# A new order of all engines' work in a fused Mamba-2, cross-attention and FFN block, with nine more filler matmuls

### What does this kernel compute?

```python
# x [4, 1024, 256]; context [4, 77, 256]; 16 heads of 16 channels, state 64
def mamba2(inp):                                   # first layer
    logA = einsum(W_logA, x) + b_logA
    XBC  = silu(einsum(W_XBC, x) + b_XBC)          # X 16, B 64, C 64 per head
    cum  = cumsum(logA, axis=time)
    A_ss = where(causal, exp(cum_i - cum_j), 0)
    Y    = einsum(A_ss * einsum(C, B), X)
    return ((einsum(W_gate, x) + b_gate) * Y) @ W_out.T + b_out
x = layernorm(x + mamba2(x))
x = layernorm(x + cross_attention(x, context, mask))   # softmax over 77
x = layernorm(x + relu(x @ W1 + b1) @ W2 + b2)         # 256 -> 1024 -> 256
```

### Which lines change?

The lists of TensorE, ScalarE, VectorE and GpSimd are put in another order, and most of TensorE's calls take other banks. SyncE's list and all functions stay as they are, so the same operations run on the same data. The only operations added are fills: they stand at nine places with 21 matmuls in all (12 at the head) instead of five places with 12 (8 at the head). The hunk of TensorE is shown in full, of the others the first part.

```diff
--- before.py
+++ after.py
@@ -559,116 +559,120 @@
                     last = eng.matmul(bk[0:S, 0:D], ctxT[:, i, :], kvw[:, i, D:2 * D], start=i == 0, stop=i == 1)
                 last.then_inc(v_mm, 1)
 
-            fill(0, 8)
+            fill(0, 12)
             tok(4, 0, 2)
             fill(4, 1)
             tok(0, 4, 6)
-            fill(0, 1)
+            fill(0, 2)
             tok(1, 0, 2)
             fill(4, 1)
+            tok(2, 4, 6)
+            bc(0, 0, 0, 2)
             cum(0, 4)
-            tok(2, 0, 6)
-            bc(0, 0, 2, 4)
-            keys(0)
-            tok(3, 6, 2)
-            tok(5, 0, 4)
-            gate(0, 6)
-            values(7)
-            gate(1, 6)
-            tok(6, 0, 2)
-            bc(0, 1, 4, 6)
-            cum(1, 0)
-            cum(2, 1)
-            tok(7, 2, 4)
-            ecum(0, 0)
-            suffix(6)
-            diff(0, 0, 2)
-            diff(0, 1, 4)
-            bc(1, 0, 0, 6)
-            gmat(0, 0, 2)
-            pre_state(4)
+            gate(0, 5)
+            tok(3, 0, 6)
+            fill(4, 1)
+            tok(5, 2, 4)
+            fill(0, 1)
+            gate(1, 0)
+            tok(6, 6, 2)
+            bc(0, 1, 0, 4)
+            cum(1, 6)
+            suffix(7)
+            tok(7, 0, 2)
+            keys(4)
+            diff(0, 0, 0)
+            values(5)
+            ecum(0, 6)
+            cum(2, 7)
+            gmat(0, 0, 0)
+            diff(0, 1, 2)
+            bc(1, 0, 4, 6)
+            pre_state(2)
+            gmat(0, 1, 0)
+            state_turn(0, 2)
+            cum(3, 3)
+            diff(1, 0, 4)
+            state_in(0, 6)
+            y(0, 7)
+            inter(0, 6)
+            state_turn(1, 0)
+            diff(1, 1, 2)
+            diff(2, 0, 4)
+            bc(1, 1, 0, 6)
+            gmat(1, 0, 2)
+            out_proj(0, 4)
+            fill(5, 1)
             ecum(1, 5)
-            cum(3, 0)
-            gmat(0, 1, 2)
-            diff(1, 0, 6)
-            state_turn(0, 4)
-            diff(1, 1, 0)
-            state_in(0, 5)
-            inter(0, 2)
-            y(0, 3)
-            gmat(1, 0, 4)
-            state_turn(1, 0)
-            gmat(1, 1, 6)
-            diff(2, 0, 0)
-            bc(1, 1, 2, 4)
+            state_in(1, 2)
+            gmat(1, 1, 0)
+            gmat(2, 0, 6)
+            inter(1, 3)
             diff(2, 1, 0)
-            inter(1, 6)
-            y(1, 7)
-            out_proj(0, 6)
-            ecum(2, 7)
-            out_proj(1, 2)
-            gmat(2, 0, 3)
-            state_in(1, 2)
-            diff(3, 0, 5)
-            gmat(2, 1, 0)
+            ecum(2, 4)
             state_turn(2, 2)
-            x1_turn(0, 5)
-            gmat(3, 0, 6)
-            x1_turn(1, 3)
-            query(0, 2)
-            inter(2, 0)
+            y(1, 3)
+            inter(2, 2)
+            gmat(2, 1, 4)
+            out_proj(1, 3)
+            x1_turn(0, 0)
+            diff(3, 0, 6)
+            diff(3, 1, 2)
+            state_in(2, 0)
+            ecum(3, 1)
+            query(0, 6)
             y(2, 1)
-            state_in(2, 0)
-            score_max(0, 2)
+            x1_turn(1, 0)
+            score_max(0, 4)
             query(1, 0)
+            gmat(3, 0, 2)
+            score_max(1, 4)
+            state_turn(3, 0)
             out_proj(2, 1)
             mx_turn(0, 0)
-            diff(3, 1, 2)
-            score_max(1, 4)
-            state_turn(3, 0)
-            ecum(3, 1)
             gmat(3, 1, 2)
             score(0, 4)
-            mx_turn(1, 0)
-            x1_turn(2, 1)
-            inter(3, 2)
+            inter(3, 0)
+            mx_turn(1, 1)
+            fill(2, 1)
+            x1_turn(2, 2)
             y(3, 3)
             query(2, 0)
-            score(1, 4)
-            out_proj(3, 0)
-            pv(0, 1)
+            out_proj(3, 1)
+            score(1, 2)
+            pv(0, 0)
+            x1_turn(3, 1)
             score_max(2, 2)
-            x1_turn(3, 0)
-            pv(1, 6)
-            mx_turn(2, 7)
-            query(3, 0)
-            attn_proj(0, 7)
-            score_max(3, 0)
-            score(2, 4)
-            attn_proj(1, 0)
-            mx_turn(3, 1)
-            fill(2, 1)
-            score(3, 0)
-            x2_turn(0, 4)
-            pv(2, 5)
-            x2_turn(1, 6)
-            pv(3, 7)
-            attn_proj(2, 5)
-            ffn1(0, 0, 0)
-            attn_proj(3, 2)
+            pv(1, 1)
+            query(3, 2)
+            mx_turn(2, 0)
+            attn_proj(0, 3)
+            score_max(3, 4)
+            score(2, 0)
+            attn_proj(1, 4)
+            mx_turn(3, 5)
+            fill(6, 1)
+            score(3, 4)
+            x2_turn(0, 0)
+            pv(2, 1)
+            x2_turn(1, 2)
+            pv(3, 3)
+            attn_proj(2, 0)
+            ffn1(0, 0, 1)
+            attn_proj(3, 0)
             ffn1(0, 1, 6)
-            x2_turn(2, 2)
             ffn1(0, 2, 4)
-            x2_turn(3, 3)
-            ffn1(0, 3, 0)
-            ffn1(1, 0, 2)
-            ffn1(1, 1, 6)
-            ffn1(1, 2, 0)
-            ffn2(0, 4)
-            ffn1(1, 3, 2)
-            ffn2(1, 0)
-            ffn2(2, 1)
-            ffn2(3, 0)
+            x2_turn(2, 0)
+            x2_turn(3, 1)
+            ffn1(0, 3, 2)
+            ffn1(1, 0, 0)
+            ffn1(1, 1, 4)
+            ffn1(1, 2, 6)
+            ffn1(1, 3, 0)
+            ffn2(0, 2)
+            ffn2(1, 3)
+            ffn2(2, 0)
+            ffn2(3, 1)
 
         @block.scalar
         def _(eng):
@@ -799,83 +803,83 @@
             tok(0, 0)
             tok(0, 1)
             tok(1, 0)
-            cum_hi(0)
             tok(1, 1)
             tok(2, 0)
             tok(2, 1)
             bc(0, 0, 0)
+            cum_hi(0)
             bc(0, 0, 1)
             tok(3, 0)
             tok(3, 1)
             tok(5, 0)
             tok(5, 1)
-            w1_hi()
             tok(6, 0)
             tok(6, 1)
             bc(0, 1, 0)
+            bc(0, 1, 1)
             cum_hi(1)
-            bc(0, 1, 1)
             tok(7, 0)
-            cum_hi(2)
             tok(7, 1)
             exp_table()
-            ecum(0)
             decay_pre()
             exp_diff(0, 0)
+            ecum(0)
+            cum_hi(2)
             exp_diff(0, 1)
             silu_table()
             bc(1, 0, 0)
             bc(1, 0, 1)
+            state_turn(0)
             cum_hi(3)
             exp_table()
-            ecum(1)
-            state_turn(0)
             exp_diff(1, 0)
+            state_turn(1)
             exp_diff(1, 1)
-            state_turn(1)
             exp_diff(2, 0)
             silu_table()
             bc(1, 1, 0)
             bc(1, 1, 1)
             exp_table()
+            ecum(1)
+            ecum(2)
+            state_turn(2)
             exp_diff(2, 1)
-            ecum(2)
+            w1_hi()
+            x1_turn(0)
             exp_diff(3, 0)
-            x1_turn(0)
-            state_turn(2)
+            ecum(3)
             query(0)
             x1_turn(1)
...
@@ -1115,119 +1119,119 @@
             log_a(4, 0)
             log_a(4, 1)
             log_a(0, 0)
+            log_a(0, 1)
             rows2()
-            log_a(0, 1)
             log_a(1, 0)
-            cum_lo(0)
             log_a(1, 1)
             log_a(2, 0)
             log_a(2, 1)
-            mask_init()
-            keys()
+            cum_lo(0)
+            gate(0)
             log_a(3, 0)
             log_a(3, 1)
-            gate(0)
             log_a(5, 0)
+            gate(1)
             log_a(5, 1)
+            log_a(6, 0)
+            mask_init()
+            log_a(6, 1)
+            log_a(7, 0)
+            cum_lo(1)
+            keys()
             values()
-            gate(1)
-            log_a(6, 0)
-            log_a(6, 1)
-            cum_lo(1)
-            log_a(7, 0)
+            log_a(7, 1)
             cum_lo(2)
-            log_a(7, 1)
             decayed_pre()
             a_times_g(0, 0)
             state_first()
+            a_times_g(0, 1)
             cum_lo(3)
-            a_times_g(0, 1)
             state_add(0)
             y_decay(0)
             y_add(0)
+            y_mul(0)
             a_times_g(1, 0)
-            y_mul(0)
-            a_times_g(1, 1)
-            y_decay(1)
-            y_add(1)
-            y_mul(1)
             ln1_add(0)
             ln1_stats(0)
+            a_times_g(1, 1)
+            state_add(1)
+            y_decay(1)
+            a_times_g(2, 0)
+            y_add(1)
...
@@ -1346,50 +1350,50 @@
             rows_zero()
             tri_mat()
             la_zero()
+            ind_fill()
+            other_mats()
             sel_fill()
+            la_ones()
             zeros()
             rb_fill()
-            ind_fill()
             zeros2()
-            la_ones()
-            other_mats()
-            x_resid(0)
-            x_resid(1)
-            w1_lo(0)
-            w1_lo(1)
             decayed_pre()
```

(117 more changed lines are left out.)

### What did one profiled run look like?

How to read it: one execution, slowest core, us unless ns; L and a number is a source line. 1 busy time by engine, 2 the same in 40 slices (tenths; PEclk the granted TensorE clock), 3 DMA queues, 4 the chain that set the end, 5 groups by cost and what they waited for, 6 DMA issues and landing times.

```text
span 123.4 us, 3557 instructions; the slowest of 8 cores (120.4 to 123.4 us)
## 1 busy us (share of the span) xinstructions
PE 110.0 (89%) x1508; PEld 90.5 (73%) x1508; DVE 68.5 (56%) x171; ACT 68.0 (55%) x117; POOL 46.7 (38%) x70
## 2 busy tenths in 40 slices
PE   6977579999699999999999999998969998999940
PEld 5546368676578788678978886776649998999940
DVE  0525133342303468389689525877279777788561
ACT  4085814909994583996227567837763175950000
POOL 5990000005899135719705201321870300026421
PEclk9999955579855999999999999999999999999997
DMA  3589997032000000000000053000000000000121
GB/s 110 136 192 220 256 291 310 3 98 77 5 5 5 0 8 8 0 5 3 0 5 0 5 186 159 0 5 0 5 0 0 0 5 0 0 3 5 43 85 43
DMA packets 3520, 7.04 MB, mean 57 GB/s; under 512 B 544, under 2 KB 2600, under 8 KB 3248
## 3 DMA queue, kind: packets, MB, share of 16 engines
q1 hardware_dynamic: 3216, 6.48, 17.7%
q10 hardware_dynamic: 288, 0.34, 0.9%
HBM read 6.22 MB, written 0.52 MB: 55 GB/s over the span
## 4 chain that ended last, share of the span: by engine, by line
PE 67%; ACT 8%; DVE 6%; DMA 6%; SPq 5%; issue 4%; POOL 1%; POOLq 0%; ACTq 0%; DVEq 0%
PE banks L374 8%; PE banks L543 7%; PE banks L532 6%; DMA mask<-in_mask 6%; PE banks L512 3%; PE banks L442 3%; PE banks L425 3%; PE banks L273 3%; PE banks L385 3%; PE banks L338 3%; SPq L1403 2%; PE banks L498 2%; PE banks L305 2%; PE banks L485 2%; PE banks L502 2%
## 5 line engine op out<-in xcount | busy, mean ns | idle before, releaser
L1335 POOL TENSOR_TENSOR ln<-ln,w_tok 128x1 f32<-128x1 f32 x12 | 7.3, 605 | 41.2 <-DVE ln L1026 41.2
L532 PE MATMUL banks<-x_turned,w_top 128*128 128x256 f32 x64 | 12.4, 292 | 0.4 <-DVE bx_main L1104 0.4
L983 DVE TENSOR_TENSOR decay<-banks,decay 128x1024 f32<-128x1024 f32 x8 | 9.7, 1222 | 4.8 <-PE banks L374 4.8
L543 PE MATMUL banks<-w_top,hidden 128*128 128x256 f32 x64 | 11.8, 283 | 0.0
L751 ACT ACTIVATE bx_prefix<-banks,n_valid 77x1024 f32<-77x1024 f32 x8 | 8.7, 1109 | 5.5 <-PE banks L485 5.5
L532 PEld LDWEIGHTS banks<-x_turned,w_top 128*128 128x128 f32 x64 | 10.1, 191 | 0.6 <-issue 0.5
L1314 POOL TENSOR_TENSOR x_resid<-x_resid,b 128x256 f32<-128x256 f32 x4 | 2.9, 725 | 19.5 <-DMA x_resid<-in_x 19.5
L374 PE MATMUL banks<-bc 64*128 64x128 f32 x128 | 10.2, 304 | 0.0
L543 PEld LDWEIGHTS banks<-w_top,hidden 128*128 128x128 f32 x64 | 10.1, 192 | 0.0
L374 PEld LDWEIGHTS banks<-bc 64*128 64x128 f32 x128 | 8.6, 204 | 2.0 <-issue 1.6
L273 PE MATMUL banks<-w_tok,x_turned 32*128 32x178 f32 (+1 forms) x128 | 8.4, 385 | 1.7 <-DMA x_turned<-in_xt 1.1
(11 more groups left out here) (143 smaller groups left out, 265.1 us busy)
## 6 DMA issues: line engine op xcount, KB each, us to landing
w_raw<-in_w SPq DMA_DIRECT2D x2, 1024.0 KB, 8.5
x_turned<-in_xt SPq DMA_DIRECT2D x7, 128.0 KB, 4.2
w<-in_w SPq DMA_DIRECT2D x1, 768.0 KB, 9.7
kv_w<-in_kvw SPq DMA_DIRECT2D x1, 512.0 KB, 5.5
x_resid<-in_x SPq DMA_DIRECT2D x1, 512.0 KB, 3.6
out<-xd_prefix SPq DMA_DIRECT2D x4, 128.0 KB, 1.7
b<-in_b SPq DMA_DIRECT2D x1, 384.0 KB, 10.2
w_bc<-in_wb SPq DMA_DIRECT2D x1, 256.0 KB, 4.0
```

Source lines behind the costliest of these rows:

```text
L532: last = eng.matmul(bk[:, BANK * i:BANK * i + GW], w[:, kk, 128 * m:128 * m + 128], ut[:, x, g, kk, :], start=kk == x == 0 and w is w1h, s ...
L543: i = eng.matmul(bk[:, 0:D], hT[:, g, x, m, c], w[:, m, :], start=m == x == 0 and w is w2h, stop=m == 7 and x == 1)
L983: eng.tensor_tensor(e, b_g[h], e, ALU.mult).then_inc(ag, 1)
L1335: eng.tensor_tensor(s_[:, 9:10], s_[:, 8:9], mhalf, ALU.pow).then_inc(ln_rstd[k], 1)
```

### How fast was the old version?

| | before |
|---|---|
| time, median of 2 runs | 125.38 us (125.34 to 125.42) |
| the profiled execution's own time | 125.2 us |
| its span on the slowest core (core 2) | 123.4 us |
| spans of the eight cores | 120.4 to 123.4 us |
| mean granted TensorE clock of the eight cores | 0.919 to 0.978 |
| busy on core 2: TensorE, VectorE, ScalarE, GpSimd | 110.0, 68.5, 68.0, 46.7 us |

### What was expected?

TensorE was taken as the bound, hardly ever idle from about 40 us to the last FFN matmul. The terms summed as 125.4 - 2.0 - 1.5 - 1.0 + 1.2 - 0.5 = 121.6 us, range 118.0 to 125.2 us.

### Faster or slower?

The kernel now needs 2.8% less time.

| | before | after |
|---|---|---|
| time, median (lowest to highest) | 125.38 us, 10 runs (124.68 to 126.72) | 121.89 us, 11 runs (121.64 to 124.92) |
| ratio after to before, 95% interval | | 0.9721 (0.9693 to 0.9749) |
| profiled execution, its own time | 125.2 us | 122.51 us |
| span of its slowest core | 123.4 us (core 2) | 120.8 us (core 5) |
| spans of the eight cores | 120.4 to 123.4 us | 117.3 to 120.8 us |

The kernel is 2.8% faster.

What follows compares the result with a forecast made beforehand.

Steps and rivals of the forecast that it cites:

- Fills as a cost of 1.2 us: Nine more fills at 0.6 us each; four at the head hide largely, two or three others cover existing waits: 1.2 us lost.
- the first dip: Granted clock of 0.58 in the head, behind the mask wait; ScalarE's evictions become the limit, so about 1.0 us gained.
- The mask wait, 2.0 us: In the head, keys waits 2.5 us on the mask transfer; moved behind all eight token projections, it saves 2.0 us.
- The two dips of the clock, 2.5 us together: Low clock behind the mask wait and from 35 to 40 us; fills and fewer gaps win 1.0 and 1.5 us.
- The second half, 0.5 us gained: The moves there change the four waits of score and FFN by little; 0.5 us gained.
- The strongest way to the other side: Slowest core's clock still drops in one stretch, fills delay projections by 9 x 0.6 us: about 126.5 us; slower had 0.09.

### Why was the prediction right in time and wrong in its terms?

The prediction was 121.6 us, the measured time is 121.89 us. The closeness is luck: its mechanisms were real, but every term was mis-sized, and the errors cancelled. The table takes the slowest core, before (core 2) and after (core 5), and splits its span where TensorE begins the state that the four earlier chunks hand on, at 38.0 us before and at 32.6 us after:

| part | predicted | read from the two profiles |
|---|---|---|
| TensorE's idle time ahead of that state | -2.0 us (the wait for the mask) | 5.4 to 0.4 us: -5.0 us |
| its other work there, 288 matmuls both times, at a higher clock | -1.0 and -1.5 us (a low clock behind the mask wait, and from 35 to 40 us) | 26.2 to 22.9 us: -3.3 us |
| the fills there | +1.2 us (all nine) | 5.3 to 8.2 us: +3.0 us |
| all behind it | -0.5 us | 85.4 to 88.2 us: +2.8 us |
| sum | -3.8 us | span 123.4 to 120.8 us: -2.6 us |

The medians of all runs differ by 3.5 us, the two profiled executions by 2.7 us.

**The main cause of the measured gain is that TensorE now does its first 30 us with hardly a wait and at a higher clock, and that takes the new order and the four more fills at the head together.** The order takes out most of the waits: with all nine added fills out, the idle time ahead of the state is 1.5 us on the slowest core, against 5.4 us before, 2.5 us of it the wait for the mask, behind which the slowest core before had lost its clock. But then the clock is lost behind the wait for the bias rows, right after the first projection, which the new order makes longer (read from GpSimd's and VectorE's lines, not tested by a run). The four fills close that wait in the main and keep the clock. With eight fills for twelve at the head, and nothing else changed, the new kernel took 125.96 us (ratio to before 1.0086); with all nine added fills out, 126.09 us (1.0046). The old order with eleven more fills, four of them at the head and six ahead of the context's keys, took 123.69 us (0.9867). So neither half shows the gain of 2.8% (0.9721) alone.

**Fills as a cost of 1.2 us: wrong in sign.** The prediction counted "nine more fills" as 1.2 us of load, with four at the head that "hide largely", and gave the fills no credit in the first dip. They did not hide: the first projection starts at 6.54 us on core 5 after and at 4.82 us on core 2 before, and the fills ahead of the state take 3.0 us more of TensorE. Yet taking the nine out costs 4.2 us (126.09 against 121.89 us; 3.2% by the ratios), in the main since the other work ahead of the state then takes 26.3 us on the slowest core and not 22.9. The row that could have warned was on other cores than the slowest: on core 1 before, without any mask wait, the 16 projection matmuls took 1.57 us each (the sixth 1.41) until 22 us. The windows show a granted clock of 1.00 there, which only durations contradict.

**The mask wait, 2.0 us: right in that it goes and nothing takes it over, but the reason given was not enough.** TensorE's wait for the mask went from 2.5 us to none, and two more waits with it, 1.1 us for an input transfer and 1.0 us for ScalarE's decay, which the prediction did not count. The reason given was that the next calls have their inputs. But with keys and values moved alone the old kernel took 127.94 against 125.30 us: ScalarE's cast of w1, queued ahead of an eviction, waited 5.3 us for its transfer, and VectorE and TensorE after it, 4.6 us. The change had moved that cast to the second half as well. The page "TensorE: Matmul & The Clock Gate" of the Trainium skill, section "Architectural detail: the array is 16× 32×32, not 1× 128×128", calls ScalarE's and VectorE's queues strictly first in, first out; the trace agrees: the eviction behind the cast starts at 25.7 us, as the cast (from 23.9 us, 1.9 us long) ends.

**The two dips of the clock, 2.5 us together: right in kind, too small, and the second did not go as told.** The same 288 matmuls ahead of the state take 3.3 us less on the slowest core, though that core still has a second dip, 25 to 30 us at 0.50. On four other cores, without that dip, they take 19.1 to 19.4 us, and the state starts at 28.4 to 29.2 us.

**The second half, 0.5 us gained: wrong in sign.** Between the first and the last query 2.5 us are given back. GpSimd does the remainders of w1 there, moved out of the head, in front of a layer norm root of 0.5 us. With three of the four moved behind the roots the wait falls from 1.8 to 0.4 us and the kernel takes 119.56 us (0.9443). So the gain in the head, 5.4 us, was really larger than what the result shows.

The strongest way to the other side was that the clock drops in one stretch and the fills cost their full length, at 126.5 us. Its sum does not come out as written: 125.4 plus 9 x 0.6 less 2.5 us is 128.3 us. Both of its parts happened (the second dip, and 3.0 us of fills ahead of the state), but more than their price came back, as the waits were gone and the projections behind the fills ran in 0.82 instead of 1.50 us.

### What carries over to other kernels?

Before a short multi-engine kernel is reordered, look whether its matmuls run at the full clock from the first one on, on every core, and by their durations; here four dummy matmuls, which let the first projection start later and so closed or shortened a wait of 0.7 to 1.8 us behind it on half of the cores, were worth 3.6% (ratio 1.0086 without and 0.9721 with them). Moving one waiting call can lay bare the next wait in another engine's queue, as the 5.3 us wait for w1 here, so look at what stands ahead of the following evictions in the other engines' lists. Small jobs at the start count too: two clears on GpSimd stretched a cast on VectorE from 0.35 to as much as 1.57 us here, and TensorE waited for its result. When a long side job is moved out of the head, check that it does not land in front of a tiny instruction on the critical path.

### What was not expected of the hardware?

- The granted clock fell also where TensorE was busy throughout: on core 5 after it was busy 4.96 and 4.99 of 5 us from 15 to 25 us, then the clock was 0.50. The page "TensorE: Matmul & The Clock Gate", section "HAM oscillation — how this bites in real kernels", in the Trainium skill ties the low clock to gaps in TensorE's work. That the dips behind the 1.5 us wait for the bias rows (eight fills at the head) and the 1.6 us wait for the mask (old order, more fills) follow a gap agrees with it; this one does not, and the measurement decides. What sets it off is open.
- The same wait does not cost the same on every core. With twelve fills at the head two cores waited 0.8 and 0.9 us for the bias rows and kept the full clock; with eight, core 7 waited 0.9 us, and its projections went from 0.89 us (the second) to 1.57 us (the third).
- VectorE's cast of the bias rows, 0.35 us by itself, took up to 1.57 us where it started while GpSimd cleared two tiles, and then ended 0.19 to 0.24 us behind the second clear, in the profiles of all eight kernels.
- The windows can print a granted clock of 1.00 where the durations are those of the low clock. Core 1 before shows 1.00 from 5 to 25 us while its projections take 1.57 us; why is open, and a slowest core is best read by its durations:

```profile
10.00:15.00 5.00, 5.00 (x44) 3.85 (x48) 2.01 (x7) 2.98 (x5) 0.00 (x0) 1.00 0.99 247
```
